# A transformer block on one core: how the first head's score operands reach their place

## The chip, the cores and the metric

The kernel runs on one core of a Trainium2 chip. A core has TensorE (PE, matrix products), VectorE (DVE), ScalarE (ACT, exponentials and copies), GpSimd (POOL) and SyncE (SP, here the main issuer of DMAs), which run on their own and meet only in semaphores; ScalarE and GpSimd issue DMAs too. SBUF is the memory on the core, with 128 partitions; PSUM takes the products. The metric is the device time of one execution in microseconds. Lower is better.

## What is computed

The input x is 8 sequences of 1024 tokens with 256 features. The block is attention and then a feed-forward part, each behind a layer norm without weights and each added to its input:

```python
qkv = layernorm(x) @ Wqkv                     # 16 heads of 16
q_rot, k_rot = rotate(q), rotate(k)           # rotary embedding
num = exp(q_rot @ k_rot.T * scale)            # per head, 1024 x 1024
den = sum(exp(q @ k.T * scale), axis=-1)      # of q and k without rotation
attn = where(causal, num / den, 0)
x = x + (attn @ v) @ Wout + bout
h = layernorm(x)
x = x + square(relu(h @ Ws1)) @ Ws2 + routed  # routed: 8 experts, top 2
```

The denominator is taken over all keys and from the plain q and k; the numerator is masked and comes from the rotated ones. So each head needs two sets of scores, and exponentials are the largest part of the work. The routed weights are truncated to whole numbers, so the experts are run only if a weight of 1 comes out.

## The kernel before

**Units and steps.** A batch (one sequence) is worked in four units of four heads each (`HG = 4`). A unit has 50 steps, listed in `STEPS`: 32 "den" steps, one for each head and block of 128 queries, and 18 "num" steps over five chunks of the masked numerator. For the first unit of all (`ORDER_FIRST`) they come as 15 den steps, the first num chunk, 2 den, the second chunk and so on. At each step TensorE multiplies a q block with k into one of three score tiles (`RING = 3`), ScalarE takes the exponential, and TensorE may only use a tile again when the exponential three steps back is done. The order on each engine is written out by hand; between the steps TensorE has side work from `SIDE` (the v projection, the q/k projection of the next unit, and so on), which all goes through one PSUM bank, `side`. The next side product waits until VectorE has taken the one before (`taken[...]`), and TensorE works in order, so a late VectorE holds the score products behind it. In the first unit the q/k projection of the next unit stands at steps 1 and 2 and the first v projection at step 3.

**The operands of the scores.** The q and k of a unit come out of one projection as 128 partitions (64 rows of q, 64 of k; row d*4 + h belongs to head h) and two halves of 512 tokens. They are split into three bfloat16 parts, high, middle and low, whose sum is the float32 value (`PARTS = 3`). A score product then uses six pairs of parts (`Q_TERMS`, `K_TERMS`), which lie as 96 rows in `stack`: 16 features by six terms. To get there, the parts are written to DRAM (`scratch`, named `qk_parts` in the trace) and read back with the features as rows: for q and for k six fills each, one per term. This is done twice in a unit, for the plain values (kind 0) and the rotated ones (kind 1). Line numbers below are those of the kernel before.

**The start, before the first unit.** The first unit has no unit before it to hide behind, so its head is written apart:

- TensorE runs unread products (`keep_busy`, line 624, counts in `WARM_UP`, line 167) first, then the four transposes of the normalised tokens (`xt_tile`, line 692) with `WARM_UP[1]` products behind each of the first three and `WARM_UP[2]` behind the last, then the q/k projection of unit 0 (line 706), `WARM_UP[3]` products, waits (lines 933 to 935), `WARM_UP[4]` products, and the batch. One unread product shows as two matmul instructions in the trace.
- VectorE makes the layer norm (line 994; tile 2 and 3 only when tile 0 and 1 are transposed, since they share the buffer), splits the plain halves (lines 1338 to 1342), rotates both halves and splits them again in `first_split` (lines 1347 to 1352 and 1330 to 1334). The rotated parts go into `parts`, the buffer that held the plain ones, so a wait for the plain send (`first_sent`) stands ahead of each split, and before the batch VectorE waits until the rotated parts are sent as well (`rot_sent`, 32), since the next unit's plain parts go into the same buffer.
- GpSimd makes the first products of the rotation (line 535) and the low rotated parts (line 539); `low_ready` counts 1, 2 for the plain halves and 3, 4 for the rotated ones.
- SP sends the plain halves (`first_parts`, line 418), waits for both, and reads back with `first_fill` (line 346): six fills of q for heads 0 and 1 (`first_stacked`), six of q for heads 2 and 3 (`plain_stacked[0]`). Then it waits for `low_ready` 4, sends the second rotated half, reads k for heads 2 and 3, and goes on with the twelve fills of the rotated stack (`fill_stacks`, line 393). ScalarE's queue reads k of heads 0 and 1 and sends the first rotated half (line 605).
- TensorE waits for `first_stacked` before its first den step and for `plain_stacked[0]` before the first den step of head 2, the seventeenth product of that kind (lines 907 and 909); before the first num step it waits for the rotated stack (line 913).

After that, each batch's VectorE work begins with the next unit's q/k tile (`qk_tile`, lines 1030 to 1041): it waits for the sends of the parts that it will overwrite, for `low_ready` (at the start 4), and takes the product (line 1034). SP's `send_parts` waits for the stack (line 372) before it overwrites the scratch in DRAM.

## Time and profile before

| what | before |
|---|---|
| time, median of three runs | 1618.52 us (1616.33 to 1618.64) |
| profiled execution | 1615.4 us, of which the span 1613.7 us |
| mean granted TensorE clock | 0.997 of full speed |
| PE busy | 1508.5 us, 93% |
| ACT busy | 1559.3 us, 97% |
| DVE busy | 1022.8 us, 63% |
| POOL busy | 470.4 us, 29% |

The profile is of one execution. Its times are microseconds from the start of the span. Busy time of TensorE counts matmuls that overlap in the pipeline, so its 93% is no statement on how much of its power is used. A row of the timeline gives the start, how long the group of instructions took, the engine (PEld is the loading of weights; SPq and ACTq are issues of DMAs on the queues of SP and ScalarE), the line, the operation with target and source, and the number of instructions; in brackets stands how long the engine idled just before and what ended that. The chain of waits is followed back from the last instruction, at each step to what released it or to the instruction before it on its engine.

### The profile page before, as it was taken

To read this page: it belongs to the slowest core of one execution; us is meant where nothing else is said; L and a number is where in the kernel's file an instruction comes from. 1 tells how busy PE (TensorE), PEld (TensorE's weight loads), DVE (VectorE), ACT (ScalarE), POOL (GpSimd) and SP (SyncE) were. 2 spreads that over 40 slices of the span, in tenths; PEclk is the share of its full clock that TensorE was granted. 3 is DMA by queue.
4 is the path that set the end of the run, shared out by engine and by line. 5 is a ranking of instruction groups with operands and counts; after the bars stand their busy time and mean duration, and the time that the engine had idled before them with its cause. 6 is when DMAs were issued, how large, how long until landed. Compare 5 with 4: busy or idle time off the path is not lost.

```text
span 1613.7 us, 26958 instructions
## 1 busy us (share of the span) xinstructions
PE 1508.5 (93%) x8670; PEld 624.2 (39%) x8670; DVE 1022.8 (63%) x2567; ACT 1559.3 (97%) x2373; POOL 470.4 (29%) x857
## 2 busy tenths in 40 slices
PE   7989999999999999999999999999999999999988
PEld 6334433333333333333333333433333333333325
DVE  5454656766567675677656676676666766566626
ACT  2999999999999999999999999999999999999995
POOL 3332233222332323323233223322233222332210
PEclk9999999999999999999999999999999999999999
DMA  5522233421434314343234333343243431433310
GB/s 165 159 92 86 85 118 115 134 93 59 134 119 134 102 47 134 118 125 118 69 106 131 115 105 99 115 127 95 89 145 105 131 99 62 129 120 116 106 39 27
DMA packets 95397, 172.14 MB, mean 107 GB/s; under 512 B 15696, under 2 KB 82256, under 8 KB 83152
## 3 DMA queue, kind: packets, MB, share of 16 engines
q1 hardware_dynamic: 94656, 169.55, 33.2%
q8 instruction: 72, 1.18, 0.3%
q10 hardware_dynamic: 592, 0.79, 0.2%
q14 instruction: 77, 0.63, 0.1%
HBM read 111.55 MB, written 58.72 MB: 106 GB/s over the span
## 4 chain that ended last, share of the span: by engine, by line
ACT 73%; issue 11%; PE 9%; DVE 3%; SPq 2%; DMA 1%; POOL 1%; DVEq 1%; POOLq 0%; ACTq 0%
ACT scores L571 37%; ACT probs L581 23%; ACT sum_tiles L569 11%; PE scores L648 3%; PE y_ps L677 2%; ACT probs L583 2%; SPq L393 2%; DMA qk_parts<-parts 1%; PE side L687 1%; PE side L627 1%; PE scores L655 1%; DVEq L958 0%; POOL probs L470 0%; PE side L706 0%; DMA stack<-qk_parts 0%
## 5 line engine op out<-in xcount | busy, mean ns | idle before, releaser
L571 ACT ACTIVATE scores<-scores 128x1024 f32<-128x1024 f32 x746 | 810.7, 1167 | 18.5 <-PE scores L648 18.3
L648 PE MATMUL scores<-stack 96*128 96x512 bf16 x2048 | 576.7, 382 | 37.6 <-ACT probs L581 12.4
L581 ACT ACTIVATE probs<-scores 128x1024 f32<-128x1024 f32 x512 | 497.9, 1158 | 0.2
L477 POOL TENSOR_TENSOR parts<-rest,parts 128x512 bf16<-128x512 f32 x124 | 161.2, 1300 | 748.0 <-DVE parts L1025 719.5
L655 PE MATMUL scores<-stack 96*128 96x512 bf16 (+3 forms) x1536 | 330.5, 327 | 36.9 <-ACT scores L571 16.2
L470 POOL TENSOR_SCALAR_AFFINE_SELECT probs<-probs 128x256 f32<-128x256 f32 (+1 forms) x640 | 245.2, 411 | 344.5 <-ACT probs L583 181.9
L677 PE MATMUL y_ps<-probs,v_sb 128*32 128x512 f32 (+3 forms) x3072 | 328.1, 499 | 1.0
L648 PEld LDWEIGHTS scores<-stack 96*128 96x128 bf16 x2048 | 151.2, 97 | 445.7 <-ACT scores L571 136.7
L569 ACT ACTIVATE sum_tiles<-scores 128x1024 f32<-128x1024 f32 x278 | 315.0, 1209 | 0.2 <-PE scores L648 0.2
L1055 DVE SCALAR_TENSOR_TENSOR sum_tiles<-sum_tiles 128x512 f32<-128x512 f32 x278 | 208.9, 763 | 88.9 <-ACT sum_tiles L569 80.0
L571 ACT ACTIVATION_READ_ACCUMULATOR scores<-scores 128x1 f32 x746 | 252.4, 338 | 0.0
L655 PEld LDWEIGHTS scores<-stack 96*128 96x128 bf16 x1536 | 123.5, 97 | 252.7 <-ACT scores L571 68.3
L706 PE MATMUL side<-xnt,w_qk 128*128 128x512 f32 x248 | 128.1, 597 | 0.0
L1034 DVE COPY rest<-side 128x512 f32<-128x512 f32 x62 | 42.9, 691 | 124.5 <-PE side L706 109.4
L677 PEld LDWEIGHTS y_ps<-probs,v_sb 128*32 128x32 f32 x3072 | 60.7, 108 | 150.5 <-issue 127.8
L583 ACT ACTIVATE probs<-scores 128x1024 f32<-128x1024 f32 x64 | 68.5, 1232 | 0.3 <-PE scores L655 0.3
L687 PE MATMUL side<-w_v,xnt 128*128 128x256 f32 x256 | 66.0, 379 | 2.4 <-DVE rot L1035 2.4
L722 PE MATMUL side<-w_o,y_sb 128*128 128x256 f32 x240 | 64.2, 390 | 0.0
L1043 DVE TENSOR_TENSOR turned<-turned,sin_sb 128x512 f32<-128x512 f32 x62 | 50.6, 816 | 19.4 <-POOL parts L477 19.4
L1025 DVE CAST parts<-rest 128x512 bf16<-128x512 f32 x124 | 53.0, 427 | 9.4 <-issue 0.4
L1005 DVE COPY v_sb<-side 128x128 f32<-128x128 f32 x128 | 28.2, 283 | 43.0 <-PE side L687 42.9
L511 POOL TENSOR_TENSOR tokens<-tokens,bias 128x256 f32<-128x256 f32 x64 | 53.2, 845 | 0.0
(145 smaller groups left out, 1238.9 us busy)
## 6 DMA issues: line engine op xcount, KB each, us to landing
stack<-qk_parts SPq DMA_DIRECT2D x756, 128.0 KB, 2.6
qk_parts<-parts SPq DMA_DIRECT2D x127, 384.0 KB, 2.6
out<-x_mid SPq DMA_DIRECT2D x32, 256.0 KB, 2.9
tokens<-in_L_attn_x SPq DMA_DIRECT2D x7, 1024.0 KB, 5.5
stack<-qk_parts SPq DMA_DIRECT2D x18, 64.0 KB, 2.3
tokens<-in_L_attn_x SPq DMA_DIRECT2D x2, 512.0 KB, 4.5
probs<-in_L_attn_Wqkv SPq DMA_DIRECT2D x1, 512.0 KB, 5.8
cos_sb<-in_cos SPq DMA_DIRECT2D x1, 512.0 KB, 6.5
```

Of the source, the lines that this page charges most:

```text
L470: nc.gpsimd.affine_select(out=v, in_=v, compare_op=ALU.is_ge, fill=0.0, base=0, pattern=pattern, channel_multiplier=-1).then_inc(masked, 1)
L477: nc.gpsimd.tensor_tensor(parts[:, t % 2, 2, :], rest[:, :], parts[:, t % 2, 1, :], ALU.subtract).then_inc(low_ready, 1)
L569: nc.scalar.activation(sum_tiles[:, k % SUM_SLOTS, :], src, ACT.Exp, scale=SCALE).then_inc(exp_done, 1)
L571: nc.scalar.activation(src, src, ACT.Exp, scale=SCALE, accum_out=den[:, g % 2, i, j:j + 1]).then_inc(exp_done, 1)
L581: nc.scalar.activation(probs[:, chunk % 2, j, :], src, ACT.Exp, scale=SCALE).then_inc(exp_done, 1)
L583: nc.scalar.activation(probs[:, chunk % 2, j:j + 2, 0:HALF], src.rearrange("p (a n) -> p a n", a=2), ACT.Exp, scale=SCALE).then_inc(exp_do ...
L648: mm = nc.tensor.matmul(tile[:, half * HALF:(half + 1) * HALF], q[:, j, i * P:(i + 1) * P], k[:, j, half * HALF:(half + 1) * HALF], start= ...
L655: mm = nc.tensor.matmul(tile[:, col:col + n], k[:, h, i * P:(i + 1) * P], q[:, h, q0:q0 + n], start=True, stop=True)
L677: mm = nc.tensor.matmul(y_ps[32 * j:32 * j + 32, o0:o0 + n], v_sb[:, i, h, :, :], probs[:, (5 * g + c) % 2, j, col:col + n], start=piece i ...
L687: mm = nc.tensor.matmul(side[:, i * D:(i + 1) * D], xnt[:, k, (2 * t + i) * P:(2 * t + i + 1) * P], w_v[:, k, :], start=k == 0, stop=k == ...
L706: mm = nc.tensor.matmul(side, w_qk[:, k, g, :], xnt[:, k, half * HALF:(half + 1) * HALF], start=k == 0, stop=k == KC - 1)
L1055: nc.vector.scalar_tensor_tensor(tile[:, 0:HALF], tile[:, 0:HALF], 0.0, tile[:, HALF:C], ALU.add, ALU.add, accum_out=den[:, g % 2, i, j:j ...
```

## The change

The first head (head 0) of the first unit no longer goes through DRAM. `head_fill` copies its rows of each part from `parts` in SBUF straight into the stack, 16 rows of two pieces of 512 tokens for each term; SP issues the six of q, after both plain sends are issued, and ScalarE's queue the six of k. Both wait for the plain low parts only. Heads 1 to 3 go by DRAM as before, in twelve fills (`heads_fill`) that SP now issues one after the other, q and k, ahead of the second rotated send. TensorE's wait for them moves from the first den step of head 2 to that of head 1, the ninth product.

The rotated parts get a buffer of their own, `rot_parts`, which lies in the second chunk buffer of `probs`. VectorE then no longer waits ahead of its splits for the plain sends; it waits for them and for the first head's copies before the batch, and no longer for the rotated send. ScalarE waits for that send before its first write to the second chunk buffer.

The counts of unread products go from (22, 3, 3, 30, 22) to (19, 0, 3, 30, 13), and TensorE's wait ahead of the last of them is for the low parts and not for the plain send.

```diff
@@ -164,7 +164,7 @@
             ("down", 2), ("down", 3), ("logits", 0), ("down", 0), ("down", 1), ("routed", 0)]
 END_COPIED = [("up", 2), ("up", 3), ("t2", 0), ("t2", 1), ("up", 0), ("up", 1)]
 END_BUSY = {("norm", 1): 9, ("acc", 0): 3, ("t2", 0): 4}
-WARM_UP = (22, 3, 3, 30, 22)
+WARM_UP = (19, 0, 3, 30, 13)
 BUSY = {(1, 4): 1, (1, 5): 1, (1, 6): 1, (1, 7): 1, (2, 7): 1, (2, 8): 1}
 IN_LOOP = sum(kind == "end" for kind, _ in SIDE[G].values())
 RECIPROCALS_LAST = (5, 34)
@@ -310,6 +310,8 @@
         rot_of = [rot[:, :], y_sb[:, 0, HALF:C]]
         rest_of = [rest[:, :], y_sb[:, 1, 0:HALF]]
         turned_of = [turned[:, :], y_sb[:, 1, HALF:C]]
+        rot_parts = probs[:, 1, 0:2, :].rearrange("p a n -> p (a n)").bitcast(BF16)[:, 0:2 * PARTS * HALF]
+        rot_parts = rot_parts.rearrange("p (f x t) -> p f x t", f=2, x=PARTS)
         PARTNER = [p ^ HG for p in range(32)]
 
         program = ctx.enter_context(nc.Block())
@@ -338,12 +340,17 @@
 
         stage = probs[:, 0, 0, 0:KC * 2 * D].rearrange("p (k n) -> p k n", k=KC)
 
-        def first_fill(engine, a, term, heads, stacked):
+        def head_fill(engine, a, term):
+
+            part = (Q_TERMS, K_TERMS)[a][term]
+            rows = parts[a * DH * HG:(a + 1) * DH * HG:HG, :, part, :]
+            engine.dma_start(stack[term:ROWS:TERMS, 0, 0, a, 0:C].rearrange("d (f t) -> d f t", f=2), rows).then_inc(first_stacked, 16)
+
+        def heads_fill(engine, a, term):
 
             part = (Q_TERMS, K_TERMS)[a][term]
             src = scratch[0].rearrange("c s (d h) t -> c s d (h t)", h=HG)
-            cols = slice(heads * HG // 2 * C, (heads + 1) * HG // 2 * C)
-            engine.dma_start(stack[term:ROWS:TERMS, 0, 0, a, cols], src[part, a][:, cols]).then_inc(stacked, 16)
+            engine.dma_start(stack[term:ROWS:TERMS, 0, 0, a, C:HG * C], src[part, a][:, C:HG * C]).then_inc(plain_stacked[0], 16)
 
         @program.sync
         def _(sp):
@@ -416,23 +423,22 @@
 
             def first_parts(kind, half, sent):
                 sp.dma_start(scratch[kind, :, :, :, half * HALF:(half + 1) * HALF].rearrange("c s r t -> (s r) c t"),
-                             parts[:, half, :, :]).then_inc(sent, 16)
+                             (parts, rot_parts)[kind][:, half, :, :]).then_inc(sent, 16)
 
             sp.sem_inc(out_sent, 1)
             for half in range(2):
                 sp.wait_ge(low_ready, half + 1)
                 first_parts(0, half, first_sent[half])
+            for term in range(TERMS):
+                head_fill(sp, 0, term)
             for half in range(2):
                 sp.wait_ge(first_sent[half], 16)
             sp.sem_inc(plain_sent, 32)
-            for term in range(TERMS):
-                first_fill(sp, 0, term, 0, first_stacked)
-            for term in range(TERMS):
-                first_fill(sp, 0, term, 1, plain_stacked[0])
+            for a in range(2):
+                for term in range(TERMS):
+                    heads_fill(sp, a, term)
             sp.wait_ge(low_ready, 4)
             first_parts(1, 1, rot_sent)
-            for term in range(TERMS):
-                first_fill(sp, 1, term, 1, plain_stacked[0])
             fill_stacks(0, 0, 1, rot_sent, rot_stacked)
             batch(0, True, False)
             for b in range(1, B - 1):
@@ -536,7 +542,7 @@
                                         ).then_inc(first_product, 1)
             for half in range(2):
                 pool.wait_ge(middle_ready, half + 3)
-                nc.gpsimd.tensor_tensor(parts[:, half, 2, :], rest_of[half], parts[:, half, 1, :], ALU.subtract
+                nc.gpsimd.tensor_tensor(rot_parts[:, half, 2, :], rest_of[half], rot_parts[:, half, 1, :], ALU.subtract
                                         ).then_inc(low_ready, 1)
             pool.wait_ge(more_loaded, 16 * MORE_LOADS)
             batch(0, True, False)
@@ -577,6 +583,8 @@
                     act.wait_ge(chunk_used, at(b, 5 * G, chunk - 1))
                 if j == 0 and first and chunk < 2:
                     act.wait_ge(weights_ready, 1)
+                if j == 0 and first and chunk == 1:
+                    act.wait_ge(rot_sent, 32)
                 if c < 4:
                     nc.scalar.activation(probs[:, chunk % 2, j, :], src, ACT.Exp, scale=SCALE).then_inc(exp_done, 1)
                 else:
@@ -597,12 +605,11 @@
             for half in range(2):
                 act.wait_ge(taken["qk"], half + 1)
                 nc.scalar.activation(raw_of[half], bank(4 + half), ACT.Copy).then_inc(raw_ready, 1)
-            for half in range(2):
-                act.wait_ge(first_sent[half], 16)
+            act.wait_ge(low_ready, 2)
             for term in range(TERMS):
-                first_fill(act, 1, term, 0, first_stacked)
+                head_fill(act, 1, term)
             act.wait_ge(low_ready, 3)
-            act.dma_start(scratch[1, :, :, :, 0:HALF].rearrange("c s r t -> (s r) c t"), parts[:, 0, :, :]).then_inc(rot_sent, 16)
+            act.dma_start(scratch[1, :, :, :, 0:HALF].rearrange("c s r t -> (s r) c t"), rot_parts[:, 0, :, :]).then_inc(rot_sent, 16)
             batch(0, True)
             for b in range(1, B):
                 batch(b, False)
@@ -905,7 +912,7 @@
                         if first and g == 0:
                             if s == FIRST_DEN[G + 1]:
                                 pe.wait_ge(first_stacked, FILLS * 16)
-                            if step == ("den", HG // 2, 0):
+                            if step == ("den", 1, 0):
                                 pe.wait_ge(plain_stacked[0], FILLS * 16)
                         elif s == FIRST_DEN[unit_of(b, g)]:
                             pe.wait_ge(plain_stacked[parity], at(b, 2 * FILLS * 16, (g // 2 + 1) * FILLS * 16))
@@ -932,7 +939,7 @@
             keep_busy(WARM_UP[3])
             pe.wait_ge(raw_ready, 2)
             pe.wait_ge(taken["qk"], 2)
-            pe.wait_ge(first_sent[1], 16)
+            pe.wait_ge(low_ready, 2)
             keep_busy(WARM_UP[4])
             batch(0, True, False)
             for b in range(1, B - 1):
@@ -1327,11 +1334,11 @@
                 layernorm(tokens[0], 0, t, xn_ready)
 
             def first_split(half, src):
-                nc.vector.tensor_copy(parts[:, half, 0, :], src)
-                settle()
-                nc.vector.tensor_tensor(rest_of[half], src, parts[:, half, 0, :], ALU.subtract)
-                settle()
-                nc.vector.tensor_copy(parts[:, half, 1, :], rest_of[half]).then_inc(middle_ready, 1)
+                nc.vector.tensor_copy(rot_parts[:, half, 0, :], src)
+                settle()
+                nc.vector.tensor_tensor(rest_of[half], src, rot_parts[:, half, 0, :], ALU.subtract)
+                settle()
+                nc.vector.tensor_copy(rot_parts[:, half, 1, :], rest_of[half]).then_inc(middle_ready, 1)
 
             for half in range(2):
                 dve.wait_ge(first_ready, half + 1)
@@ -1351,9 +1358,10 @@
                 dve.wait_ge(first_product, half + 1)
                 nc.vector.tensor_tensor(rot_of[half], rot_of[half], turned_of[half], ALU.add)
                 settle()
+                first_split(half, rot_of[half])
+            for half in range(2):
                 dve.wait_ge(first_sent[half], 16)
-                first_split(half, rot_of[half])
-            dve.wait_ge(rot_sent, 32)
+            dve.wait_ge(first_stacked, FILLS * 16)
             batch(0, True, False)
             for b in range(1, B - 1):
                 batch(b, False, False)
```

## Rows read from the trace of the kernel before

**Rows 1.** Page, chain that ended last, by engine, share of the span.
```profile
ACT 73%; issue 11%; PE 9%; DVE 3%; SPq 2%; DMA 1%; POOL 1%; DVEq 1%; POOLq 0%; ACTq 0%
```

**Rows 2.** Chain of waits in order of time, 0 to 110 us: start, us, what.
```profile
5.26 8.07 PE side L627 x44
...
17.87 1.97 PE scores L706 x4
...
35.84 2.73 DMA qk_parts<-parts
...
54.73 0.60 PE scores L648 x2
```

**Rows 3.** Timeline, 11 to 34 us: start, us, instructions, idle before and its releaser.
```profile
11.54 1.38 DVE L994 TENSOR_SCALAR xn<-tokens,mean_var,rstd 128x256 f32<-128x256 f32 x4
...
13.17 0.60 PE L696 MATMUL scores<-ident,xn 128*128 128x128 f32 x4
...
13.81 0.74 DVE L994 TENSOR_SCALAR xn<-tokens,mean_var,rstd 128x256 f32<-128x256 f32 x2 [0.88 <-PE scores L696]
...
17.13 0.60 ACT L592 ACTIVATE xnt<-scores 128x512 f32<-128x512 f32 x1 [0.51 <-PE scores L696]
...
21.38 11.77 PE L627 MATMUL side<-ident 128*128 128x128 f32 x104
```

**Rows 4.** Timeline, DMA issues on the queues of SP and ScalarE, 24 to 51 us.
```profile
24.83 0.36 SPq L418 DMA_DIRECT2D qk_parts<-parts  x1
...
27.45 7.75 SPq L346 DMA_DIRECT2D stack<-qk_parts  x12
27.46 4.04 ACTq L346 DMA_DIRECT2D stack<-qk_parts  x6
...
36.26 3.67 SPq L346 DMA_DIRECT2D stack<-qk_parts  x6
...
40.04 8.26 SPq L393 DMA_DIRECT2D stack<-qk_parts  x12
...
50.52 0.36 SPq L376 DMA_DIRECT2D qk_parts<-parts  x1
```

**Rows 5.** Timeline, the first score products and what they wait for, 33 to 42 us.
```profile
33.92 1.04 PE L648 MATMUL scores<-stack 96*128 96x512 bf16 x4 [0.77 <-DMA stack<-qk_parts]
...
34.66 1.16 POOL L539 TENSOR_TENSOR parts<-y_sb,parts 128x512 bf16<-128x512 f32 x1 [3.16 <-DVE parts L1334]
...
36.94 0.60 PE L648 MATMUL scores<-stack 96*128 96x512 bf16 x2
...
38.59 0.69 DVE L1034 COPY rest<-side 128x512 f32<-128x512 f32 x1 [4.02 <-DMA qk_parts<-parts]
...
39.94 1.13 PE L687 MATMUL side<-w_v,xnt 128*128 128x256 f32 x4 [2.40 <-DVE rot L1035]
...
41.54 1.01 ACT L571 ACTIVATE scores<-scores 128x1024 f32<-128x1024 f32 x1 [2.90 <-PE scores L648]
```

**Rows 6.** Timeline, the first numerator products and their exponentials, 51 to 57 us.
```profile
51.24 0.60 PE L655 MATMUL scores<-stack 96*128 96x512 bf16 x2
...
52.54 1.03 PE L655 MATMUL scores<-stack 96*128 96x512 bf16 x4
...
52.74 3.76 ACT L581 ACTIVATE probs<-scores 128x1024 f32<-128x1024 f32 x4
```

**Rows 7.** Issue durations on SP by line, whole run: ns least, median, most.
```profile
L360 SPq DMA_DIRECT2D w_o<-in_L_attn_Wout x8: 418/423/467, 4.0 to 7.3; - x8
...
L393 SPq DMA_DIRECT2D stack<-qk_parts x756: 484/589/1443, 40.0 to 1533.5; - x189
```

**Rows 8.** Windows of TensorE: stretch, us, PE busy (instructions), granted clock, DMA share, GB/s.
```profile
36.00:40.00 4.00, 1.60 (x7) 1.00 0.64 180
88.00:92.00 4.00, 2.30 (x10) 1.00 0.00 0
93.50:96.50 3.00, 3.00 (x6) 0.50 0.40 137
```

## The prediction, made before the changed kernel was run

> **What bounds the kernel now.** I read the chain of waits first [rows 1]. Over the whole span it runs on ScalarE for 73%: the exponentials set the pace, each batch follows from the one before, and a change that touches only the first unit can do no more than move the start of that pace. So the question is where the first unit gets its first exponentials from. The chain in order of time answers it [rows 2]: up to 13.3 us it runs through products that nobody reads (44 instructions, 8.07 us), then through transposes mixed with more of them, then the first q/k projection at 17.87, then a long VectorE chain, and at 35.84 through the sending of the rotated parts, 2.73 us. At 54.73 it reaches the score products, and from there it is paced by ScalarE and TensorE together.
>
> The timeline of 33 to 42 us shows how the send acts [rows 5]. The first score product runs at 33.92, when the plain stack has landed. But VectorE stands idle for 4.02 us until 38.59, waiting for the rotated parts to leave the buffer that it shares; TensorE, which works in order, stands at the v projection until VectorE has taken the q/k product (39.94); so ScalarE idles 2.90 us until 41.54. The first score product is therefore not what counts: the fifth is.
>
> **Fewer unread products.** Each counts as two instructions (22 give the 44 of [rows 2]), and at full rate 104 take 11.77 us [rows 3], 0.113 each. The first number, 22 to 19, takes 6 x 0.113 = 0.68 us off: the first transposes move from 13.17 to 12.49. VectorE's four normalisations of the first two tiles run from 11.54 for 1.38 us [rows 3], so tile 0 is there by about 12.3 and does not hold them. The second number, 3 to 0, takes away three groups of 6, but not all of that time comes back, since tile 2 may only be normalised when tile 0 is transposed: 12.49 + 0.64 (13.17 to 13.81 [rows 3]) = 13.13, two tiles of 0.74 each on VectorE to 14.61, transposes at 14.66, ScalarE's copy at 15.30 for 0.60, and the projection 0.14 after it (17.13 + 0.60 to 17.87 [rows 2, 3]): 16.04. **Gain here: 1.83 us**, and VectorE's chain behind it moves by as much. The last number, 22 to 13 (18 x 0.113 = 2.0 us), lies in time in which TensorE waits for the stack, and is worth nothing by itself.
>
> **Rotated parts in a buffer of their own.** VectorE no longer waits for the rotated parts to be sent; what is late next is the last low part from GpSimd, done at 34.66 + 1.16 = 35.82 [rows 5], with the 1.83 at 33.99. VectorE takes the next unit's product at 34.02 and not at 38.59: 4.57 earlier, of which 2.74 is this edit. The v projection goes to 35.37 and the fifth exponential to 36.97. The new waits (plain parts sent, first stack landed) are over by 29.5, and the one put on ScalarE before its second chunk stands behind scores that need the same send.
>
> **First head's rows straight from SBUF.** The second plain send is issued at 23.00 (24.83 [rows 4] less 1.83). No row of the trace shows a copy from SBUF to SBUF. For its issue I take that of the fills of half the heads, 3.67/6 = 0.61 us, since it has the same 16 strided target rows; the ends are 0.42 (16-row weight loads) and 1.44, the longest fill [rows 7]. On SP six run from 23.42 (0.42 after a send, as at 35.84 and 36.26 [rows 2, 4]) to 27.1, on ScalarE's queue six from 23.0 to 27.0 (4.04 [rows 4]). The last of the old fills ended its issue at 31.5 and the product began at 33.92, so 2.4 for the landing: 29.5. TensorE's unread products end about then too: 60 from 19.55 and 26 more, 86 x 0.113 = 9.7, 29.3. The first product is 4.4 us earlier, but this gain is not on the path: four products with the projection between them take 36.94 + 0.60 - 33.92, some 3.6 us, to 33.1, and the fifth waits for VectorE until 35.37. So this edit has 2.2 us to spare; a landing 2 us slower costs nothing.
>
> **The other heads.** The twelve fills of three heads follow on SP: 12 x 0.646 (7.75 for 12 [rows 4]) from 27.1, to 34.9, landed by 37.3. They are now needed by the ninth product and not the seventeenth. With three score tiles that product waits for the sixth exponential, two exponentials of 1.01 us and their small readouts after 36.97, about 39.2. Cover of 1.9 us, so nothing.
>
> **What is late next: the rotated stack.** SP keeps its order. Before, it sent the second rotated half at 35.84 [rows 2], issued six more plain fills, and began the twelve rotated fills at 40.04; the stack was complete at about 50.45, since SP's next send, which waits for it (line 372), is issued at 50.52 [rows 4]. Now the six stand ahead of the send, which is issued at 34.9 although its data are ready at 33.99; 34.9 + 2.73 [rows 2] = 37.65, fills from 37.7, 2.34 earlier than before: complete at 48.1. Before, these twelve took 8.26 us; at the run's median of 0.589 [rows 7] and a gap of 0.04 they take 7.55, 0.7 less: 47.4. The first numerator product stood at 51.24 [rows 6], not held by the stack; with the 4.57 it would stand at 46.67. So **the stack becomes the wait, 0.7 to 1.5 us long.** From its landing R the order on TensorE gives: numerator product at R, the second 1.30 later behind half a projection (51.24 to 52.54 [rows 6]), exponentials of 0.94 (3.76 for four [rows 6]), the second of which ends at R + 1.30 + 0.64 + 0.94, some 2.9 (0.64 from product to reader, as above); the next denominator product follows at R + 3.0. Before, it ran at 54.73 [rows 2]. The gain is 51.7 - R: 3.6 us for 48.1 and 4.3 for 47.4. I take 4.0, about the middle.
>
> **Sum.** 1.83 + 2.74 - 0.57 = 4.0 us. Behind 54.73 I find nothing that would eat it, since each later unit hangs on the one before. The profiled execution is 1615.4 us (span 1613.7 and 1.7 around it), so 1611.4. The median of the runs shown is 1618.52, 3.1 above the profiled one; I put the same gain on it: **1614.5 us**. What a measurement of this kernel can tell from no change is about 0.2%, 3.2 us; the forecast lies not far beyond.
>
> **Rivals.**
> *The clock falls where the unread products were* (chance 0.15). TensorE's granted clock is not fixed here: at 93.5 to 96.5 us it stands at 0.50, the lower level, after a stretch in which TensorE was busy 2.30 of 4 us [rows 8]. Against it: after 36 to 40 us, busy 1.60 of 4, it stayed at 1.00 [rows 8]. In the changed kernel 12.5 to 16.0 holds 16 transposes and one group of six products. If the clock fell there, the first projection, 1.97 us for four instructions [rows 2], would take about twice that, and the whole gain of the first edit would be given back: 4.0 - 1.9 = 2.1, 1616.4 us. The Trainium skill (TensorE: Matmul & The Clock Gate, Part 4: PE-mode transpose) speaks for this rival: it says that transposes do not count as TensorE activity the way other products do. By that rule the new stretch is nearly idle and the time would be the 1616.4 of the sentence before; no run here shows transposes alone yet.
>
> *SP issues the short copies fast* (0.15). At 0.42 each, R comes 1.15 earlier, the rotated stack is hardly late, and the cap of 4.57 holds: 1613.9 us.
>
> *SP issues them slowly* (0.15). Six copies stand ahead of everything else on SP, so each 0.1 us more on one moves R by 0.6. Up to about 0.73 each the gain stays over 3.2; from 1.27 on it is gone (51.7 - 47.75 = 3.95, over six); at the longest fill's 1.44 [rows 7] the kernel is 1.0 us slower: 1619.5. For it: 1.44 does occur on this queue, and a copy between two strided places has more to work out. Against it: the median is 0.589. I give a half of this chance to a loss of the whole gain or more.
>
> *The gain is hidden anyway* (0.05): something in the first batch that I take as chained is timed by the tokens' load or the weights, and the end does not move: 1618.5.
>
> **How the numbers follow.** The forecast (gain 3.3 to 4.4) has 0.50. Faster by over 0.2%: most of the forecast (0.40), nearly all of the fast issue (0.14), a little of the others (0.02): 0.56. Slower by over 0.2%: the far end of the slow issue and a lower clock in some other new idle time, of which there are two (33 to 35 and 46.7 to 47.7): 0.07. Within: 0.37. The range runs from 1611.9 (the cap of 1613.9, less 2 us of scatter: the three runs before lie 2.3 us apart) to 1617.9 (clock rival with the late end of R).
>
> **What would show it.** Right: first projection near 16.0; VectorE's take of the next unit's product near 34.0 with GpSimd's low part as releaser; first score product near 29.5 followed by an idle TensorE until 35.4; first numerator product held by the stack at 47.4 to 48.2; the first denominator product behind the first chunk near 50.7. Wrong: a granted clock under 1.00 before 20 us; short copies with issues far from 0.61; a ninth product that waits for the plain stack; a numerator product at 46.7 with no wait; a gain at 75 us that is gone by 200 us.

## The result and the profile after

The changed kernel took 1613.07 us (median of 20 runs, 1610.88 to 1616.35). The kernel before, run beside it, took 1617.05 us (20 runs, 1614.20 to 1618.64). The ratio of all runs is 0.9978 with an interval of 0.9971 to 0.9985: faster by 3.6 us (2.4 to 4.7); the two medians differ by 3.98. The ratio lies just past the 0.2% that the prediction set as the least that can be told from no change, and the interval reaches to both sides of that bound. The 20-run median of before is 1.5 us below the three runs from which the prediction started; 1617.05 less the predicted 4.0 is 1613.05.

The page of the changed kernel, parts 1 and 4 (busy time by engine; the chain that ended last):

```profile
PE 1502.6 (93%) x8628; PEld 618.8 (38%) x8628; DVE 1023.6 (63%) x2567; ACT 1561.0 (97%) x2373; POOL 471.0 (29%) x857
...
ACT 64%; issue 10%; PE 9%; SPq 6%; DVE 5%; DMA 5%; DVEq 1%; POOL 1%; ACTq 0%; POOLq 0%
```

The profiled execution took 1613.8 us (span 1612.1, mean clock 0.999). ScalarE still carries most of the chain; its 73% [rows 1] became 64% because this chain runs through fills of the stack in later batches more often (SPq and DMA, 3% before, 11% now). What the change did stands in the timeline of the first 51 us (line numbers have moved by up to 7; L634 is the old L627, L703 the old L696, L713 the old L706, L655 and L662 the old L648 and L655, L694 the old L687):

```profile
5.26 6.84 PE L634 MATMUL side<-ident 128*128 128x128 f32 x38 [5.26 <-POOL ident L460]
...
11.50 2.87 DVE L1001 TENSOR_SCALAR xn<-tokens,mean_var,rstd 128x256 f32<-128x256 f32 x8
...
12.29 1.30 PE L703 MATMUL scores<-ident,xn 128*128 128x128 f32 x8 [0.18 <-DVE xn L1001]
...
15.86 3.67 PE L713 MATMUL scores<-xnt,w_qk 128*128 128x512 f32 x8
...
22.84 4.06 ACTq L347 DMA_DIRECT2D stack<-parts  x6
...
23.23 3.98 SPq L347 DMA_DIRECT2D stack<-parts  x6
...
27.34 7.75 SPq L353 DMA_DIRECT2D stack<-qk_parts  x12
...
28.96 1.03 PE L655 MATMUL scores<-stack 96*128 96x512 bf16 x4
...
34.03 0.69 DVE L1041 COPY rest<-side 128x512 f32<-128x512 f32 x1 [1.46 <-POOL probs L545]
...
35.13 0.58 SPq L425 DMA_DIRECT2D qk_parts<-probs  x1
35.37 1.13 PE L694 MATMUL side<-w_v,xnt 128*128 128x256 f32 x4 [2.79 <-DVE rot L1042]
...
36.97 1.01 ACT L577 ACTIVATE scores<-scores 128x1024 f32<-128x1024 f32 x1 [2.92 <-PE scores L655]
...
38.04 7.44 SPq L400 DMA_DIRECT2D stack<-qk_parts  x12
...
47.72 0.60 PE L662 MATMUL scores<-stack 96*128 96x512 bf16 x2 [0.88 <-DMA stack<-qk_parts]
...
50.73 0.60 PE L655 MATMUL scores<-stack 96*128 96x512 bf16 x2 [0.25 <-ACT probs L589]
```

Read it against the rows before. The first score product moved by 5.0 us, 33.92 [rows 5] to 28.96, but after four of them TensorE stands idle for 2.79 us, and the fifth exponential moved by 4.57, 41.54 [rows 5] to 36.97. What releases VectorE is no longer the send of the rotated parts [rows 5] but GpSimd's low part. The rotated stack, which held nothing before [rows 6], now holds the first numerator product for 0.88 us. The denominator product behind the first numerator chunk stood at 54.73 [rows 2] and stands at 50.73: 4.00 us earlier. I call that product **the marker**; every experiment below is read at it too.

The copies themselves, by line: least, median and most ns of the issue, then the landing in us:

```profile
L347 SPq DMA_DIRECT2D stack<-parts x6: 582/620/709, 23.2 to 26.6; - x6
...
DMA to landing us min/median/max: 1.8/1.9/2.8
```

They are issued no faster than fills from DRAM [rows 7]. Behind the marker the lead holds: the group of four score products at 80.12 in the trace before is at 76.13, 3.99 earlier, and ScalarE's exponential at 203.48 is at 199.46, 4.02 earlier. Yet the two profiled spans differ by only 1.6 us. The waits of TensorE over the whole run show one sort of wait in which this execution lost time again:

```profile
PE scores L662 <- DMA stack<-qk_parts: 4.7, 6, 1.5
```

In the trace before this sort of wait came to 1.6 us in 3, and in a second profiled execution of the changed kernel to 1.2 us in one, with a span of 1610.3 us. So it comes and goes between executions and isn't put down to the change; the medians are what counts for the end, the marker for the mechanism.

### The profile page after: what moved, and what is told of

The parts are those of the page before. It is cut to its first block, busy times and chain, and to the rows that moved or that the text cites. A ratio compares the mean times of both kernels' runs of the same rounds, so it can differ in the third digit from the quotient of the medians.

```text
span 1612.1 us, 26874 instructions
## 1 busy us (share of the span) xinstructions
PE 1502.6 (93%) x8628; PEld 618.8 (38%) x8628; DVE 1023.6 (63%) x2567; ACT 1561.0 (97%) x2373; POOL 471.0 (29%) x857
## 4 chain that ended last, share of the span: by engine, by line
ACT 64%; issue 10%; PE 9%; SPq 6%; DVE 5%; DMA 5%; DVEq 1%; POOL 1%; ACTq 0%; POOLq 0%
ACT scores L577 33%; ACT probs L589 20%; ACT sum_tiles L575 9%; SPq L400 6%; DMA qk_parts<-parts 3%; PE scores L655 2%; PE y_ps L684 2%; ACT probs L591 2%; PE scores L662 2%; DMA stack<-qk_parts 1%; DVEq L965 1%; DMA tokens<-in_L_attn_x 1%; POOL parts L483 1%; PE side L694 1%; PE side L713 1%
## 5 line engine op out<-in xcount | busy, mean ns | idle before, releaser
L655 PE MATMUL scores<-stack 96*128 96x512 bf16 x2048 | 575.9, 382 | 36.7 <-ACT probs L589 12.7
L662 PE MATMUL scores<-stack 96*128 96x512 bf16 (+3 forms) x1536 | 330.6, 328 | 40.3 <-ACT scores L577 15.7
L655 PEld LDWEIGHTS scores<-stack 96*128 96x128 bf16 x2048 | 151.5, 97 | 443.1 <-ACT scores L577 132.9
L577 ACT ACTIVATION_READ_ACCUMULATOR scores<-scores 128x1 f32 x746 | 242.5, 325 | 0.0
L662 PEld LDWEIGHTS scores<-stack 96*128 96x128 bf16 x1536 | 123.4, 97 | 256.5 <-ACT scores L577 69.3
L713 PE MATMUL side<-xnt,w_qk 128*128 128x512 f32 x248 | 127.7, 595 | 0.0
L694 PE MATMUL side<-w_v,xnt 128*128 128x256 f32 x256 | 66.0, 379 | 2.8 <-DVE rot L1042 2.8
```

Source lines behind the costliest of these rows:

```text
L577: nc.scalar.activation(src, src, ACT.Exp, scale=SCALE, accum_out=den[:, g % 2, i, j:j + 1]).then_inc(exp_done, 1)
L655: mm = nc.tensor.matmul(tile[:, half * HALF:(half + 1) * HALF], q[:, j, i * P:(i + 1) * P], k[:, j, half * HALF:(half + 1) * HALF], start= ...
L662: mm = nc.tensor.matmul(tile[:, col:col + n], k[:, h, i * P:(i + 1) * P], q[:, h, q0:q0 + n], start=True, stop=True)
L713: mm = nc.tensor.matmul(side, w_qk[:, k, g, :], xnt[:, k, half * HALF:(half + 1) * HALF], start=k == 0, stop=k == KC - 1)
```

## The experiments

Each was timed beside the kernel before on the same chip; the ratio is to that. The three columns in between are starts in us in the kernel's profiled execution.

| kernel | first q/k projection | v projection | marker | ratio and interval |
|---|---|---|---|---|
| before | 17.87 | 39.94 | 54.73 | 1 |
| changed | 15.86 | 35.37 | 50.73 | 0.9978 (0.9971 to 0.9985) |
| changed, second time | 15.92 | 35.42 | 51.90 | 0.9974 (0.9964 to 0.9983) |
| 1 own buffer alone | 17.52 | 37.77 | 52.88 | 0.9985 (0.9976 to 0.9993) |
| 2 fewer products alone | 15.96 | 38.02 | 55.44 | 0.9997 (0.9989 to 1.0006) |
| 3 both, no direct copies | 15.95 | 35.86 | 50.66 | 0.9972 (0.9960 to 0.9983) |
| 4 changed, products given back | 17.24 | 36.76 | 53.26 | 0.9986 (0.9977 to 0.9994) |
| 5 changed, shared buffer | 15.92 | 39.93 | 57.23 | 1.0018 (1.0009 to 1.0027) |
| 6 as 2, idle time filled | 15.93 | 38.02 | 52.81 | 0.9989 (0.9979 to 0.9999) |
| 7 changed, idle time filled | 15.91 | 35.42 | 50.98 | 0.9974 (0.9962 to 0.9987) |
| 8 changed, six more copies | 15.91 | 35.42 | 54.26 | 1.0001 (0.9993 to 1.0010) |
| 9 changed, four fills on ScalarE's queue | 15.90 | 35.42 | 51.90 | 0.9964 (0.9950 to 0.9977) |
| 10 as 9, idle time filled | 15.94 | 35.47 | 50.27 | 0.9967 (0.9956 to 0.9977) |
| 11 as 9, earlier take by VectorE | 15.90 | 33.86 | 48.98 | 0.9951 (0.9937 to 0.9964) |

### The three edits one by one

**1. The buffer alone**, on the kernel before; the diff's parts for `rot_parts`, its wait on ScalarE and VectorE's waits, and nothing else:

```diff
+        rot_parts = probs[:, 1, 0:2, :].rearrange("p a n -> p (a n)").bitcast(BF16)[:, 0:2 * PARTS * HALF]
...
-                dve.wait_ge(first_sent[half], 16)
                 first_split(half, rot_of[half])
-            dve.wait_ge(rot_sent, 32)
+            for half in range(2):
+                dve.wait_ge(first_sent[half], 16)
```

> The kernel before with only the buffer of their own for the rotated parts; all heads go through DRAM in the old order, old counts of unread products. Theory: VectorE takes the next unit's product at 35.85 instead of 38.59, but the rotated stack is complete no earlier than before (49.7 to 50.45) and becomes the wait, so the denominator product behind the first chunk stands at 52.7 to 53.5 instead of 54.73: gain 1.2 to 2.0 us, not the 2.7 by which VectorE is earlier. Rival B, the direct copies carry the change: gain under 0.5 us. Rival C, the stack does not matter: gain 2.7 us.

The marker came 1.85 us earlier, the time fell by 2.4 us (1.1 to 3.9). Of the 1.85, some 0.35 is not the edit's: the first projection of this execution stood at 17.52 and not at 17.87, and nothing ahead of it was changed. VectorE's take moved by 2.16, so some 1.81 is left for the edit, not 2.74. GpSimd's low part was done at 35.47, but here the take waits for TensorE's q/k product, which stands behind score products that came by DRAM. The stack's wait is there at once. VectorE's take and the numerator product of this kernel are

```profile
36.43 0.69 DVE L1038 COPY rest<-side 128x512 f32<-128x512 f32 x1 [2.18 <-PE side L710]
...
49.86 0.61 PE L659 MATMUL scores<-stack 96*128 96x512 bf16 x2 [0.62 <-DMA stack<-qk_parts]
```

**2. Fewer unread products alone**, on the kernel before:

```diff
-WARM_UP = (22, 3, 3, 30, 22)
+WARM_UP = (19, 0, 3, 30, 22)
```

> The kernel before with only the first two counts of unread products cut: (19, 0, 3, 30, 22). Theory (the steps of the prediction, with the size seen in the changed kernel): the first q/k projection starts near 15.9 instead of 17.87, everything behind it moves by the same 2.0 us, the rotated stack too, so the first denominator product behind the first chunk (54.73 before) stands near 52.7 and the time falls by 2.0 us (about 0.12%). Rival A, the granted clock falls without the products: a clock under 1.00 before 20 us and a gain of 0.0 to 0.3 us. Rival B, the direct copies carry the whole change: the early start alone is worth nothing, gain under 0.5 us.

A miss. The first projection stood at 15.96 as expected and VectorE's take moved from 38.59 [rows 5] to 36.68, 1.91 earlier; but the marker came 0.7 later than before and the time stayed. The rows of this kernel's timeline, then its windows of TensorE (stretch, us, busy and instructions, granted clock, DMA share, GB/s):

```profile
36.68 0.69 DVE L1034 COPY rest<-side 128x512 f32<-128x512 f32 x1 [4.01 <-DMA qk_parts<-parts]
38.02 2.07 PE L687 MATMUL side<-w_v,xnt 128*128 128x256 f32 x4 [2.75 <-DVE rot L1035]
...
55.44 0.61 PE L648 MATMUL scores<-stack 96*128 96x512 bf16 x2 [0.31 <-ACT probs L581]
```

```profile
34.00:37.30 3.30, 1.28 (x4) 1.00 0.68 199
37.30:44.10 6.80, 6.08 (x14) 0.50 0.57 175
```

TensorE idled for 2.75 us before the v projection (2.40 before [rows 5]); from 37.30 the granted clock is at its lower level, 1.2 GHz, for 6.8 us, and the v projection takes 2.07 us where it took 1.13 [rows 5]. That the fall is what ate the gain is a guess here; experiment 6 tests it.

**3. Both, without the direct copies**: experiment 1 with the `WARM_UP` line of experiment 2. All of head 0 goes by DRAM as before.

> The changed kernel without the direct copies: buffer of their own and counts (19, 0, 3, 30, 22), all heads through DRAM in the old order. Theory: the copies are not on the path. The first score product comes near 31.9 instead of 28.96, its four are done by 35.5, VectorE takes its product near 33.9, the rotated fills start near 38.0 as in the changed kernel, and the denominator product behind the first chunk stands near 50.7: gain 4.0 us over the kernel before, the same as the changed kernel within 0.3. Rival B, the direct copies carry the change: the first product 2.9 us later than in the changed kernel shows at the end, gain 1 us or less.

The first score product is at 31.19, 2.2 us later than in the changed kernel (it stands behind the 22 unread products that this kernel keeps), and the marker at 50.66, where the changed kernel has 50.73. The ratios don't differ either. So the direct copies, the headline of the change, add nothing at the end. The timeline of this kernel shows why they aren't missed:

```profile
31.19 1.04 PE L652 MATMUL scores<-stack 96*128 96x512 bf16 x4
...
34.52 0.69 DVE L1038 COPY rest<-side 128x512 f32<-128x512 f32 x1 [1.85 <-PE side L710]
...
35.86 1.13 PE L691 MATMUL side<-w_v,xnt 128*128 128x256 f32 x4 [1.04 <-DVE rot L1039]
...
38.13 7.47 SPq L395 DMA_DIRECT2D stack<-qk_parts  x12
...
47.54 0.61 PE L659 MATMUL scores<-stack 96*128 96x512 bf16 x2 [0.21 <-DMA stack<-qk_parts]
```

Most of the 2.2 us is taken out of TensorE's idle time ahead of the v projection (1.04 us here, 2.79 in the changed kernel). The rest is not free: VectorE's take again waits for TensorE's q/k product, and the v projection comes 0.49 us later than in the changed kernel (0.40, counted from the first projection). The rotated stack hides that: its fills begin at 38.13 as they do at 38.04 in the changed kernel, and the numerator product waits for them for 0.21 us here and 0.88 there. So the copies are worth 0.4 to 0.5 us ahead of the stack and nothing behind it.

**4. The products given back** in the changed kernel:

```diff
-WARM_UP = (19, 0, 3, 30, 13)
+WARM_UP = (22, 3, 3, 30, 13)
```

> The changed kernel with the first two counts of unread products put back: (22, 3, 3, 30, 13). Theory: the first projection is back at 17.87, VectorE takes its product near 36.0, the rotated stack is complete near 49.7, the denominator product behind the first chunk stands near 52.7: gain over the kernel before 2.0 us, half of the changed kernel's. Rival B, the direct copies carry the change: gain 3.5 us or more. Rival A, the clock: no difference to the changed kernel, since what the products cost they would give back.

The time is 2.3 us below before (1.0 to 3.7), some 1.3 to 1.9 us above the changed kernel, though the intervals overlap. The v projection came 1.39 later than in the changed kernel, not 2: with 44 unread products the first projection stood at 17.24 here, at 17.52 in experiment 1 and at 17.87 [rows 2] in the profiled execution before. The rest of this kernel's 2.5 us at the marker goes with a fall of the clock to the lower level from 37.34 to 40.76.

**5. The buffer shared again** in the changed kernel; the waits that this needs come back, the direct copies stay:

```diff
-        rot_parts = probs[:, 1, 0:2, :].rearrange("p a n -> p (a n)").bitcast(BF16)[:, 0:2 * PARTS * HALF]
-        rot_parts = rot_parts.rearrange("p (f x t) -> p f x t", f=2, x=PARTS)
+        rot_parts = parts
...
-                first_split(half, rot_of[half])
-            for half in range(2):
                 dve.wait_ge(first_sent[half], 16)
-            dve.wait_ge(first_stacked, FILLS * 16)
+                dve.wait_ge(first_stacked, FILLS * 16)
+                first_split(half, rot_of[half])
+            dve.wait_ge(rot_sent, 32)
```

> The changed kernel with the rotated parts back in the shared buffer: direct copies and new counts stay. The splits must then wait until the plain send and the first head's copies have left the buffer (29.0). Theory: the first rotated split starts at 29.0 instead of 26.55, everything behind it on VectorE is 2.4 us later, the second rotated half is sent at 36.2 and gone at 39.0, VectorE takes the next product at 39.0 (38.59 before), and TensorE stands idle from 32.6 to 40.3, so its clock falls too: denominator product behind the first chunk at 55.1 or later, 0.4 to 3 us slower than the kernel before. Rival B, the direct copies carry part of the change: at least 1 us faster than before.

Slower than before by 2.9 us (1.5 to 4.4). In this kernel's timeline VectorE's first rotated split waits until the first head's copies have left the shared buffer, so that GpSimd's last low part is done at 35.90 (35.82 before [rows 5]); the rotated send follows it and again holds VectorE:

```profile
28.59 0.43 DVE L1336 CAST parts<-rot 128x512 bf16<-128x512 f32 x1 [2.04 <-DMA stack<-parts]
...
35.93 0.37 SPq L424 DMA_DIRECT2D qk_parts<-parts  x1
38.58 0.69 DVE L1040 COPY rest<-side 128x512 f32<-128x512 f32 x1 [3.92 <-DMA qk_parts<-parts]
...
39.93 2.08 PE L693 MATMUL side<-w_v,xnt 128*128 128x256 f32 x4 [6.15 <-DVE rot L1041]
```

The v projection is where it was before, 39.94 [rows 5]: the earlier start goes into the wait for the copies, and the two other edits together bring nothing without the buffer. And after an idle time of 6.15 us the clock is at 0.50 from 34.8 to 45.0; the marker is 2.5 us later than before.

### Does the clock matter?

**The changed kernel a second time**, with no edit.

> The changed kernel itself, beside the others of this call. Theory: first denominator product behind the first chunk near 50.7, first numerator product held by the rotated stack at 47.7, gain of about 4 us in an execution without a lower clock before that point. Where the granted clock falls in TensorE's idle time ahead of the first v projection (32.6 to 35.4), as it did in the runs with only the counts or with the counts put back, 0.5 to 2.7 us of it are lost; the profile shows which it was.

Its median repeats the result: 0.9974, 4.2 us (2.7 to 5.8). Its profiled execution differs from the first in one place. Windows of TensorE in the first profiled execution of the changed kernel:

```profile
12.00:16.00 4.00, 3.53 (x24) 1.00 0.43 80
33.00:40.00 7.00, 4.20 (x19) 1.00 0.53 171
```

and in the second:

```profile
32.30:35.70 3.40, 0.62 (x3) 1.00 0.65 206
35.70:39.10 3.40, 3.40 (x9) 0.50 0.44 145
```

The idle time ahead of the v projection is the same, 2.79 and 2.78 us; in the one execution the clock stayed at 2.4 GHz, in the other it fell to 1.2 for 3.4 us, and the marker stood at 51.90 in place of 50.73. The first of the two is the exception: of the six profiled executions with an idle time of 2.75 to 2.79 us ahead of the v projection (both of the changed kernel and those of experiments 2, 4, 8 and 9), it alone had no fall.

**6. Experiment 2 with the idle time filled**: eight unread products into a free score tile ahead of the v projection.

```diff
+                        if first and g == 0 and s == 3:
+                            pe.wait_ge(exp_done, 2)
+                            keep_busy(8, score_tile(s + 1))
```

> The kernel before with the counts (19, 0, 3, 30, 22), as run alone, and eight unread products into the free score tile in TensorE's idle time ahead of the first v projection (35.3 to 38.0). Theory: the run with the counts alone lost its 2.0 us to a granted clock of 0.50 from 37.3 to 44.1, which began in that idle time; with the products the clock stays at 1.00 up to 50 us, the denominator product behind the first chunk stands near 52.7, and the gain is 2.0 us. Rival: the loss there had another cause (the stack, VectorE); then the product stays near 55.4 and the gain under 0.7 us whatever the clock.

Windows of TensorE in this kernel, the same stretches as in experiment 2:

```profile
34.00:37.30 3.30, 3.17 (x21) 1.00 0.72 199
37.30:44.10 6.80, 5.74 (x26) 1.00 0.50 147
```

The clock stays, the v projection starts at the same 38.02 but takes 1.13 us, and the marker is at 52.81: 1.92 earlier than before, as experiment 2 should have been, and 2.63 earlier than it was. For the profiled executions this shows that the fall ate the gain of experiment 2. The ratios, 0.9989 and 0.9997, lean the same way, but their intervals overlap.

**7. The changed kernel with the same filling.**

> The changed kernel with eight unread products into the free score tile in TensorE's idle time ahead of the first v projection (32.6 to 35.4). Theory: that idle time costs the changed kernel a fall of the granted clock in a part of its executions (one of the two profiled ones, 1.2 us at the denominator product). With the products the clock stays at 1.00 up to 50 us, that product stands at 50.7, and the median lies 0.3 to 0.7 us under the changed kernel's. Rival: the falls there are as rare or as cheap as to make no difference.

The clock is 1.00 from 32 to 40 and the marker at 50.98, like the undisturbed execution of the changed kernel. The ratio isn't different from the changed kernel's. What the fall costs at the end, on the average of its executions, is below what these runs can tell.

### The stack as the next wait

**8. Six more copies on SP**, behind the first head's, into rows of the stack that aren't used yet (SP and VectorE wait for them ahead of the batch; VectorE's take stays at 34.08):

```diff
+            for term in range(TERMS):
+                rows = parts[0:DH * HG:HG, :, Q_TERMS[term], :]
+                sp.dma_start(stack[term:ROWS:TERMS, 1, 0, 0, 0:C].rearrange("d (f t) -> d f t", f=2), rows).then_inc(spare, 16)
```

> The changed kernel with six more copies from SBUF to SBUF on SP behind the first six (the same rows into the second unit's stack, which is overwritten later). Theory: SP is 3.9 us later at everything behind them, the rotated stack is complete near 51.6, the first numerator product waits until then, the denominator product behind the first chunk stands near 54.6 (R + 3.0): the gain of the changed kernel is gone, time within 0.5 us of the kernel before. Rival C, the stack does not matter: 50.7 as in the changed kernel.

Issues of 3.90 us more put the rotated send at 38.88 (3.75 later) and the fills at 41.77. The timeline of this kernel:

```profile
41.77 7.44 SPq L401 DMA_DIRECT2D stack<-qk_parts  x12
...
51.24 0.61 PE L667 MATMUL scores<-stack 96*128 96x512 bf16 x2 [2.68 <-DMA stack<-qk_parts]
...
54.26 0.60 PE L660 MATMUL scores<-stack 96*128 96x512 bf16 x2 [0.25 <-ACT probs L594]
```

The marker follows the stack: 3.52 later at the numerator product, 3.53 later at the marker, 3.02 between the two as in the changed kernel (3.01). The time went up to that of before. This execution had a fall of the clock at 36 to 39.5 as well, but the wait of 2.68 us for the stack hides it.

**9. Four of the twelve fills on ScalarE's queue** (k of heads 1 to 3), so that the rotated send comes sooner on SP:

```diff
-                for term in range(TERMS):
+                for term in range(4 * a, TERMS):
                     heads_fill(sp, a, term)
...
+            for half in range(2):
+                act.wait_ge(first_sent[half], 16)
+            for term in range(4):
+                heads_fill(act, 1, term)
             act.wait_ge(low_ready, 3)
```

> The changed kernel with four of the k fills of heads 1 to 3 issued on ScalarE's queue, in its idle time before the first score product, instead of SP's. Theory: SP reaches the second rotated send at 33.8 and not at 35.1, the rotated stack is complete near 46.4, the first numerator product no longer waits for it (46.7), and the denominator product behind the first chunk stands near 50.2: 4.55 us before 54.73, half a microsecond better than the changed kernel. Rival: the stack's wait is not what holds that product; then 50.7 as in the changed kernel.

The send moved to 33.88 and the fills to 36.56, 1.48 earlier, and the stack holds nobody any more. But the profiled execution had the fall (36.3 to 39.7), so its marker of 51.90 says nothing on the stack. 0.9964 isn't told from the 0.9974 that the changed kernel had beside it. **10** is the same with the filling of experiment 6:

> The kernel with four fills on ScalarE's queue and the same eight unread products. Theory: without a fall of the clock the first numerator product stands at 46.7, since the rotated stack is complete at 46.2, and the denominator product behind the first chunk at 50.2, 4.55 us before 54.73. Rival: the stack's wait of one microsecond in the changed kernel is not what holds that product; then 50.7.

With the clock at 1.00 the numerator product is at 46.77 with no wait and the marker at 50.27, 0.46 before the changed kernel. The v projection of this execution is 0.10 later than there, 35.47, so the stack's wait costs the changed kernel some 0.56 at the marker.

**11. VectorE takes the next unit's product after the third low part**, not the fourth, on top of experiment 9:

```diff
-                dve.wait_ge(low_ready, at(b, 16, 4 * g + t))
+                dve.wait_ge(low_ready, 3 if isinstance(b, int) and b == 0 and g == 1 and t == 0 else at(b, 16, 4 * g + t))
```

> The kernel with four fills on ScalarE's queue, and VectorE takes the next unit's product after the third low part and not the fourth (GpSimd's last low part touches none of what it writes). Theory: VectorE takes it at 32.6 instead of 34.0, the v projection goes to 34.0, the idle time of TensorE ahead of it shrinks to 1.4 us; the rotated stack (46.4) is then the wait again by 1.1 us and the denominator product behind the first chunk stands near 49.4: 5.3 us before 54.73, 1.3 better than the changed kernel. Rival: VectorE and GpSimd slow each other when they run at once and the gain over the changed kernel stays under 0.8.

```profile
32.53 0.68 DVE L1045 COPY rest<-side 128x512 f32<-128x512 f32 x1
33.86 1.13 PE L698 MATMUL side<-w_v,xnt 128*128 128x256 f32 x4 [1.24 <-DVE rot L1046]
...
45.96 0.61 PE L666 MATMUL scores<-stack 96*128 96x512 bf16 x2 [0.63 <-DMA stack<-qk_parts]
...
48.98 0.60 PE L659 MATMUL scores<-stack 96*128 96x512 bf16 x2 [0.25 <-ACT probs L589]
```

In this timeline VectorE's take is 1.50 earlier than in the changed kernel, the idle time ahead of the v projection is 1.24 us, and the marker is 5.75 us before that of the kernel before. At 1609.52 us (five runs) it beats both kernels: 0.9951, 7.9 us (5.8 to 10.2). That is more than the marker shows, and where the rest comes from is open. Its interval lies below that of the changed kernel's twenty runs (0.9971 to 0.9985) and meets that of the second time at 0.9964. It overlaps that of experiment 9, on which it is built, so what the earlier take is worth by itself is read at the marker alone: 1.29 against experiment 10. It would hardly stand at 32.53 without the direct copies: in experiment 3, which has none, the q/k product that is taken released VectorE at 34.52 only. No run tried the earlier take without them.

## Why the prediction held, and where it didn't

The sum held: 4.0 us of gain at the marker, 4.00 in the trace; 3.6 (2.4 to 4.7) at the end. In the trace the terms are 2.01 for the earlier start, 2.56 from there to the v projection and 0.57 lost to the stack, where 1.83, 2.74 and 0.57 were forecast. That they meet to the hundredth is luck, three times over: two misses behind the first step cancel, the trace before had the latest start of three, and the first profiled execution of the changed kernel is the one of six that escaped the fall of the clock. The step that failed is what the direct copies have to spare, and with it the share of the buffer. Step by step:

- **Fewer unread products: mis-sized, and with the wrong bound.** Forecast 1.83 us, transposes at 12.49 when the 38 products end. They ended at 12.10, and the transposes waited for VectorE's normalisations ("0.18 <-DVE xn" in the timeline). In the ten other profiled executions with 38 products these took 5.97 to 7.18 us, and the projection stood at 15.90 to 15.96 each time. So the products no longer set the start, and the prediction's words that the normalisations don't hold the transposes were wrong. With 44 products the projection stood at 17.24, 17.52 or 17.87: the gain is 1.4 to 2.0 us, and the trace on which I worked had the latest of the three.
- **Own buffer: as forecast in the whole change, less by itself.** Take 34.02 forecast, 34.03 measured, released by the low part from GpSimd; v projection 35.37 both; fifth exponential 36.97 both. The low part itself ended at 33.79, 0.20 earlier than forecast, as the first step came out better; but VectorE went on 0.24 after it and not at once, and the two misses cancel. The forecast gave this edit 2.74 by itself. In experiment 1, with the heads by DRAM, VectorE's take moved by some 1.81 and waited for TensorE's q/k product, not for the low part; the rest needs the direct copies.
- **Direct copies: nothing at the marker, as forecast, but not with 2.2 us to spare.** Issue 0.62 us against the 0.61 taken; with its gaps 0.66 each, so the fills of the other heads start at 27.34 and not at 27.1. Landing 1.9 and not 2.4, first product 28.96 and not 29.5, neither of which counts at the marker: experiment 3 has neither and ends at the same place. But the 2.2 us were reckoned to the fifth score product, and VectorE's take comes sooner: it needs the q/k product that stands between the first four. In the trace before, its second half is

```profile
36.08 1.02 PE L706 MATMUL side<-xnt,w_qk 128*128 128x512 f32 x2
```

  so it ends 3.2 us behind the start of the first score product at 33.92 [rows 5]. With the forecast's 29.5 that is 32.7, only 1.3 us ahead of the take at 34.02. In experiment 3 the first score product was 2.23 later, and the take and the v projection came 0.49 later; only the stack's wait kept that from the marker.
- **The other heads: as forecast.** No product waits for the plain stack.
- **The rotated stack as the next wait: as forecast.** Send 35.13 against 34.9, numerator product 47.72 against 47.4 to 48.1, marker 3.01 behind it against 3.0. Experiment 8 moved the stack by 3.5 us and the marker followed by as much; experiment 10 took the wait away and gained 0.46, or some 0.56 with its v projection, which was 0.10 later. The forecast had it cost 0.57 at the marker. Without a wait the marker follows the numerator product by 3.5 us (51.24 to 54.73 [rows 2, 6], 46.77 to 50.27 in experiment 10), with one by 3.0, so that of the 1.05 us by which the product was late, by the same reckoning, only 0.56 reached the marker.
- **The clock rival: wrong place.** I put it where the unread products were taken out, and the Trainium skill (TensorE: Matmul & The Clock Gate, Part 4: PE-mode transpose) spoke for it there. The window of 12 to 16 us, with 16 transposes and six unread products, has the clock at 1.00, and the eight instructions of the first projection took 3.67 us in both traces. In the second execution the sixteen transposes were all that ran from 11.25 to 14.97 us (busy 2.44 of 3.72), and the clock stayed at 1.00 there too. So the traces don't bear the rival out in that stretch, and the measurement decides. The clock did fall, but in the new idle time ahead of the v projection, which the prediction named only in half a sentence of its slower chance. Five of six profiled executions with 2.75 to 2.79 us of it had the fall. It cost 1.2 us at the marker in the second profiled execution of the changed kernel, and it ate the gain of experiment 2 there. The upper end of the range, 1617.9, does not follow from the terms named for it: the clock rival with the late end of R leaves a gain of 1.7 and gives 1616.8.
- **The issue rivals** are settled by 0.62 us, between their ends. "Hidden anyway" is false for the buffer. For the products by themselves it is false at the marker (experiment 6: 1.92), and at the end by a little (1.8 us, 0.2 to 3.4). The direct copies are hidden, though by the stack and not by the loads that the rival named.

## What to carry to other kernels

Work a gain out from the event that last releases the engine which sets the pace, here the fifth score product and not the first: the most visible edit, which moved the first product by 5 us, added nothing at the end while the next wait hid it, and the removal of a wait on a shared buffer gave close to half of the gain by itself. Where work in front of a stall is taken out, the stall grows, and the clock may then fall behind it; so read the granted clock in more than one execution, and shorten the stall (experiment 11) or fill it (experiment 6). And before you work with a start from one trace, see whether a second execution has the same: this one was spread over 0.63 us.

## What the runs showed of the hardware

- The granted clock fell after an idle time of TensorE of 2.75 to 2.79 us in five profiled executions of six (3.4 to 6.8 us at 1.2 GHz); the sixth was of the same kernel as one of the five. After the idle times of 0.84 to 1.24 us in experiments 1, 3, 6, 7, 10 and 11 and of 2.40 us in the kernel before there was no fall; after 6.15 us it lasted 10.2 us. What decides at 2.8 us was not found.
- The unread products at the start run at two speeds, one instruction every 0.213 us and then one every 0.111. The windows of TensorE in the kernel before show the granted clock as 1.00 throughout:

```profile
5.26:10.00 4.74, 4.74 (x22) 1.00 1.05 391
11.00:12.00 1.00, 1.00 (x9) 1.00 1.09 159
12.00:13.00 1.00, 1.00 (x11) 1.00 1.18 197
```

  22 in 4.74 us at first, 11 in 1.00 us at the end. In the second execution of the changed kernel 12 instructions ran from 9 to 10 us already. But a window shows 1.00 also where the trace has no record of the clock, and the records begin only at 11.36 us in the kernel before, at 10.19 and 8.36 in the two executions of the changed kernel. In all fourteen traces the products change speed within 0.1 us of the first record, which says 1.00. So the slow stretch lies where nothing is recorded; about half the speed is what the lower level gives elsewhere (the v projection of experiment 2 took 2.07 us in place of 1.13), but no record shows it here. In the three kernels with 44 products the first record is at 11.36, 10.64 and 10.04 us, the products took 8.07, 7.72 and 7.44 us, and the first projection came at 17.87, 17.52 and 17.24, earlier by just as much as the products. Why the moment differs between executions stays open.
- A copy of 16 rows from SBUF to SBUF takes as long to issue as a fill from DRAM (0.62 and 0.59 us [rows 7]) and lands 1.9 us later.
